# Attention softmax values: value products at four column positions of the array, and another order of work in the cross stage and the first two attention turns

## The edit

The value products use a 32-column operand (16 value columns and 16 count columns of a pair of heads) and write to 32 rows of a PSUM bank; four pairs (a "side") fill the 128 rows of one bank, at four column positions of the array, and the two sides fill two banks. They are issued in two blocks of eight, one for each side. Each side is copied out by ScalarE, turned to token rows by TensorE, and divided on VectorE; the result is turned back once and copied by ScalarE for the product with the output weights. On TensorE, ScalarE, VectorE and GpSimd the cross rows, queries, search and low parts come in another order. In the first two attention turns (`brief`) the next item's rows are turned, scaled and split before the present item's queries are normalised, and the load of `x` is split further. The diff is cut to its core:

```diff
 VW = 2 * XD
-HALF = DIM // 2
-VPAD = HALF - VW
-VALUES, COUNTS, VALUES_AGAIN = VPAD, VPAD + HALF, VPAD + 2 * HALF
-VCOLS = VALUES_AGAIN + HALF
+VCOLS = 2 * VW
+SIDE = XPAIRS // 2
...
+        def brief(i):
+
+            return i.reg is None and 0 <= i.off < 2
...
-        def den_ps():
-
-            return bank[:, 7, :]
+        def side_parts(side):
+
+            turned = side_ps[side].rearrange("p (k n) -> p k n", n=VCOLS)
+            return turned[:, :, 0:VW], turned[:, :, VW:VCOLS]
...
             load_weights(0, 0)
             sp.dma_start(X[:, GT:2 * GT, :], x_tok[:, GT:2 * GT, :]).then_inc(x_second, 16)
-            sp.dma_start(X[:, 2 * GT:TILES, :], x_tok[:, 2 * GT:TILES, :]).then_inc(x_rest, 16)
-            sp.dma_start(bo_rows[:], a["L0_attn_bo"].rearrange("(o l) d -> o (l d)", o=1).broadcast_to([P, DEPTH * DIM])).then_inc(x_rest, 16)
+            sp.dma_start(X[:, 2 * GT:3 * GT, :], x_tok[:, 2 * GT:3 * GT, :]).then_inc(x_third, 16)
+            sp.dma_start(bo_rows[:], a["L0_attn_bo"].rearrange("(o l) d -> o (l d)", o=1).broadcast_to([P, DEPTH * DIM])).then_inc(bo_in, 16)
+            sp.dma_start(X[:, 3 * GT:TILES, :], x_tok[:, 3 * GT:TILES, :]).then_inc(x_rest, 16)
...
-                if (i + 1).real:
+                if (i + 1).real and not brief(i - 1):
                     norm1(i + 1)
+                if brief(i):
+                    low(i + 1, y, y1_hi, y1_lo, s_y1hi, s_y1lo)
+                    norm1(i + 2)
...
-                if (i + 1).real:
+                if (i + 1).real and not brief(i):
                     low(i + 1, y, y1_hi, y1_lo, s_y1hi, s_y1lo)
...
-                if i.real:
+                if is_group(i, first_group + 1):
                     cross_ctx(i)
                 if (i + 1).real:
                     cross_rows(i + 1)
+                if i.real:
+                    cross_queries_low(i)
+                if (i + 1).real:
                     cross_norm_in(i + 1)
-                if i.real:
-                    cross_queries_low(i)
+                    cross_ctx(i + 1)
...
+                if brief(i):
+                    scaled(i + 1, y, turn_a, 0, s_t1, s_y1, y1_hi, s_y1hi)
+                if brief(n1):
+                    queries_out(n1)
...
-                if (i + 1).real:
+                if (i + 1).real and not brief(i):
                     if n2.real:
                         act.wait_ge(s_y2lo, n2.done())
                     scaled(i + 1, y, turn_a, 0, s_t1, s_y1, y1_hi, s_y1hi)
...
-            def cross_weights_out(n, upper):
-
-                sums, rows, weights = pair_sums[upper]
-                act.wait_ge(cx["pv"], n.done(XPAIRS, (1 + upper) * (XPAIRS // 2)))
-                if upper == 0 and (n - 1).real:
-                    act.wait_ge(cx["proj"], (n - 1).done())
-                act.activation(xo_raw[rows, :], sums[rows, :], ACT.Copy)
-                act.activation(xo_t[rows, :], sums[weights, :], ACT.Copy).then_inc(cx["den"], 1)
-            def cross_widen(n):
-
-                act.wait_ge(cx["rden"], n.done())
-                act.activation(den_wide[:].rearrange("p t (h d) -> p t h d", d=XD),
-                               den_rec[:].unsqueeze(3).to_broadcast([P, GT, XH, XD]), ACT.Copy).then_inc(cx["dwide"], 1)
+            def cross_sums_out(n, side):
+
+                act.wait_ge(cx["pv"], n.done(2, side + 1))
+                act.activation(sums_s[side][:], side_ps[side], ACT.Copy).then_inc(cx["sums"], 1)
+
+            def cross_xo_out(n):
+
+                act.wait_ge(cx["xot"], n.done())
+                act.activation(xo_t[:], side_ps[1], ACT.Copy).then_inc(cx["xoc"], 1)
 
             def cross_act(i):
-                if (i - 2).real:
-                    cross_weights_out(i - 2, 1)
                 if i.real:
                     cross_rows_out(i)
-                if is_group(i, first_group + 1):
+                    cross_queries_out(i)
+                    cross_queries_high(i)
                 if routes_first(i):
                     expert_rows(first_group)
                     expert_in_act(first_group, 0)
+                if (i - 2).real:
+                    cross_sums_out(i - 2, 1)
...
                     for p in range(XPAIRS):
 
                         act.wait_ge(cx["lt"], n.done(XPAIRS, p + 1))
-                        if p >= PROBS:
-                            act.wait_ge(cx["pv"], n.done(XPAIRS, p - PROBS + 1))
-                        elif (n - 1).real:
-                            act.wait_ge(cx["pv"], (n - 1).done(XPAIRS))
+                        if (n - 1).real:
+                            act.wait_ge(cx["pv"], (n - 1).done(2))
                         act.activation(prob_t[p % PROBS][:], bank[:, 2 + p % 4, :], ACT.Exp).then_inc(cx["exp"], 1)
                         if routes_first(i) and p == ROUTE_AT:
                             expert_in_act(first_group, 1)
+                if is_group(i, first_group + 1):
+                    stack_zeros(1)
+                if (i - 2).real and not is_group(i - 2, last_group):
+                    cross_xo_out(i - 2)
                 if i.real:
                     cross_blocks(i)
                 if n.real:
-                    cross_weights_out(n, 0)
+                    cross_sums_out(n, 0)
...
+                if brief(i):
+                    dve.wait_ge(*((x_third, 16) if i.off == 0 else (x_rest, 16)))
+                    stats1(i + 2)
...
+            def cross_divide(n, side):
+
+                dve.wait_ge(cx["st"], n.done(2, side + 1))
+                values, sums = side_parts(side)
+                dve.reciprocal(den_rec[:, side].rearrange("p (k m) -> p k m", m=2),
+                               sums.rearrange("p k (m d) -> p k m d", m=2)[:, :, :, 0]).then_inc(cx["rden"], 1)
+                dve.wait_ge(cx["rden"], n.done(2, side + 1))
+                for t in range(GT):
+                    heads = slice(t * SIDE * 2, (t + 1) * SIDE * 2)
+                    ins = dve.tensor_tensor(xo_tok[:, t, side, :].rearrange("p (q m d) -> p q m d", q=SIDE, m=2),
+                                            values[:, t * SIDE:(t + 1) * SIDE, :].rearrange("p q (m d) -> p q m d", m=2),
+                                            den_rec[:, side, heads].rearrange("p (q m) -> p q m", m=2).unsqueeze(3).to_broadcast([P, SIDE, 2, XD]),
+                                            ALU.mult)
+                ins.then_inc(cx["xo"], 1)
...
-                if n2.real:
-                    inverse(n2)
+                if i.real:
+                    cross_find(i)
...
+                if i.real:
+                    cross_find(i)
                 if n1.real:
                     dve.wait_ge(cx["hmaxhi"], n1.done())
                     low = hmax_t[HLOW:2 * HLOW, :]
...
+                if n2.real:
+                    cross_divide(n2, 0)
+                    cross_divide(n2, 1)
...
+                if brief(i):
+                    pe.wait_ge(s_kexp, i.done(GB))
+                    pe.wait_ge(s_hat1, (i + 1).done())
+                    turn_tiles(turn_a, hat1[(i + 1).slot(2)], s_t1)
+                if brief(n1):
+                    pe.wait_ge(s_qn, n1.done())
+                    turn_tiles(turn_b, qn, s_tq)
...
-            def weighted(n, p):
-
-                pe.wait_ge(cx["exp"], n.done(XPAIRS, p + 1))
-                upper, q = divmod(p, XPAIRS // 2)
-                sums, at = pair_sums[upper][0], (COUNTS if upper else VALUES) - VW * q
+            def weighted(n, side):
+
+                pe.wait_ge(cx["exp"], n.done(XPAIRS, SIDE * (side + 1)))
+                if side == 0:
+                    pe.wait_ge(cx["vals"], n.done())
+                    if (n - 1).real:
+                        pe.wait_ge(cx["xo"], (n - 1).done(2, 1))
                 for b in range(GB):
                     cols = slice(b * SEQ, (b + 1) * SEQ)
-                    ins = pe.matmul(sums[:, cols], vals[n.slot(2)][:, b, at:at + DIM], prob_t[p % PROBS][:, cols],
-                                    start=(q == 0 and b == 0), stop=(q == XPAIRS // 2 - 1), skip_group_check=True)
+                    for q in range(SIDE):
+                        ins = pe.matmul(side_ps[side][VCOLS * q:VCOLS * (q + 1), cols], vals[n.slot(2)][:, b, :],
+                                        prob_t[SIDE * side + q][:, cols], start=True, stop=True, skip_group_check=True)
                 ins.then_inc(cx["pv"], 1)
 
-            def turn_sums(n):
-
-                summed = fixed(pe, n.done(2))
+            def turn_sums(n, side):
+
+                copied = fixed(pe, n.done(2, side + 1))
                 pe.wait_ge(ident_ok, 1)
-                pe.wait_ge(cx["den"], summed)
+                pe.wait_ge(cx["sums"], copied)
                 for t in range(GT):
-                    ins = pe.transpose(den_ps()[:, t * P:(t + 1) * P], xo_t[:, t * P:(t + 1) * P], ident[:])
-                ins.then_inc(cx["dent"], 1)
...
+            def turn_xo(n):
+
+                divided = fixed(pe, n.done(2))
```

(149 more changed lines are left out.)

45 lines of the change are left out of this document (11 added, 34 removed).

## The computation

```python
# linear attention, six layers
xn = layernorm(x, ln1_w[i], ln1_b[i])
q, k, v = heads(xn @ wq[i]), heads(xn @ wk[i]), heads(xn @ wv[i])
context = einsum('bhnd,bhne->bhde', softmax(k, axis=-2), v)
x = merge(einsum('bhnd,bhde->bhne', softmax(q, axis=-1), context)) @ wo[i] + bo[i] + x
h = layernorm(x, ln2_w[i], ln2_b[i]) @ w1[i]
x = where(h >= 0, h, 0.01 * h) @ w2[i] + x

# cross attention, 16 heads of 8
qp = einsum('bld,ed->ble', q, Wq)
idx = argmax(einsum('bld,bmd->blm', qp, kv), axis=-1)      # one of 64 context rows for each token
mk, mv = split(einsum('bld,ed->ble', kv[idx], Wkv))        # 8 key and 8 value columns, shared by the heads
attn = softmax(einsum('bhld,bmd->bhlm', heads(qp), mk) / sqrt(8))
out = einsum('bld,ed->ble', merge(einsum('bhlm,bmd->bhld', attn, mv)), Wc)
```

## The kernel as it stood

| | before |
|---|---|
| median of three runs | 1149.29 us (1147.9 to 1150.81) |
| the profiled execution's own time | 1150.16 us |
| its span in the profile | 1147.9 us |
| mean granted TensorE clock | 0.99 |
| TensorE busy | 1094.6 us (95% of the span) |
| VectorE busy | 856.0 us (75%) |
| ScalarE busy | 696.2 us (61%) |
| GpSimd busy | 752.8 us (66%) |

### Profiler output for the unedited kernel

The page is one execution under the profiler, slowest core; times in us unless marked ns, Lnnn a source line. Parts: engine busy times, 40 slices in busy tenths (PEclk is TensorE's granted clock), DMA queues, the critical chain, the costliest instruction groups (busy, mean ns, idle before and its releaser), DMA issues.

```text
span 1147.9 us, 22452 instructions
## 1 busy us (share of the span) xinstructions
PE 1094.6 (95%) x7000; PEld 960.5 (84%) x7000; DVE 856.0 (75%) x2566; ACT 696.2 (61%) x1303; POOL 752.8 (66%) x811
## 2 busy tenths in 40 slices
PE   4899999999999999999999889999799999999997
PEld 3699999998999999999998778887678788877875
DVE  3788878877788878877877677776377777777776
ACT  3566666666666666766665555555466666666654
POOL 5778877877788778777876424552166566656665
PEclk9999999999999999999999899999899999999999
DMA  8400000010000000000000112111033334343432
GB/s 237 116 1 1 1 29 2 1 29 3 1 2 28 2 1 28 3 1 2 1 1 1 29 28 56 28 49 34 22 116 114 120 110 130 114 119 105 130 117 74
DMA packets 44186, 57.05 MB, mean 50 GB/s; under 512 B 6888, under 2 KB 20656, under 8 KB 44080
## 3 DMA queue, kind: packets, MB, share of 16 engines
q1 hardware_dynamic: 44080, 55.74, 16.2%
HBM read 46.80 MB, written 2.62 MB: 43 GB/s over the span
## 4 chain that ended last, share of the span: by engine, by line
PE 89%; DVE 4%; ACT 2%; POOL 2%; issue 2%; DMA 1%; SPq 0%; POOLq 0%; DVEq 0%; ACTq 0%
PE bank L1618 15%; PE bank L1787 15%; PE bank L1620 15%; PE bank L1619 15%; PE bank L1613 5%; PE bank L1774 4%; PE bank L1843 4%; PE bank L1760 4%; PE bank L1808 2%; PE bank L1752 2%; PE bank L1833 1%; PE bank L1829 1%; PE bank L1689 1%; POOL gated L885 1%; PE bank L1657 1%
## 5 line engine op out<-in xcount | busy, mean ns | idle before, releaser
L885 POOL TENSOR_TENSOR gated<-silu,spread 128x512 f32<-128x512 f32 x128 | 165.3, 1294 | 121.1 <-ACT silu L1148 105.1
L742 POOL TENSOR_TENSOR y_lo<-y,y_hi 128x512 fp32r<-128x512 f32 x96 | 123.2, 1283 | 117.3 <-ACT y_hi L941 117.3
L1787 PE MATMUL bank<-w,hid 128*128 128x128 f32 x1536 | 186.8, 275 | 1.2 <-DVE hid L1209 0.6
L1787 PEld LDWEIGHTS bank<-w,hid 128*128 128x128 f32 x1536 | 178.9, 192 | 2.4 <-DVE hid L1209 1.2
L948 ACT ACTIVATE leaky<-bank 128x512 f32<-128x512 f32 x192 | 115.1, 599 | 97.1 <-PE bank L1620 90.1
L1524 DVE TENSOR_TENSOR eh_lo<-bank,eh_hi 128x512 fp32r<-128x512 f32 x136 | 93.5, 688 | 65.4 <-ACT eh_hi L1138 64.8
L1209 DVE TENSOR_TENSOR hid<-bank,leaky 128x512 f32<-128x512 f32 x192 | 130.0, 680 | 4.8 <-ACT leaky L948 4.1
L1138 ACT ACTIVATE eh_hi<-bank 128x512 fp32r<-128x512 f32 x136 | 81.4, 598 | 70.4 <-DVE bank L1569 68.3
L939 ACT ACTIVATE y<-bank,ln_cols 128x512 f32<-128x512 f32 x96 | 75.3, 785 | 77.3 <-PE bank L1613 75.9
L1618 PE MATMUL bank<-y_hi,w_hi 128*128 128x512 f32 x240 | 105.0, 437 | 8.4 <-POOL y_lo L742 5.0
L1148 ACT ACTIVATE silu<-bank 128x512 f32<-128x512 f32 x136 | 81.1, 596 | 41.1 <-PE bank L1620 39.0
(11 more groups left out here) (263 smaller groups left out, 3111.8 us busy)
## 6 DMA issues: line engine op xcount, KB each, us to landing
spread<-comb_rows SPq DMA_DIRECT2D x256, 128.0 KB, 2.9
q_stack<-qp_hi SPq DMA_DIRECT2D x64, 64.0 KB, 2.0
q_stack<-qp_lo SPq DMA_DIRECT2D x32, 64.0 KB, 2.0
out_x<-final SPq DMA_DIRECT2D x7, 256.0 KB, 2.9
w_in<-in_L_attn_w SPq DMA_DIRECT2D x6, 256.0 KB, 2.6
w<-in_L_attn_w SPq DMA_DIRECT2D x6, 256.0 KB, 3.5
X<-in_x SPq DMA_DIRECT2D x2, 256.0 KB, 3.4
ctx_rows<-in_ctx SPq DMA_DIRECT2D x1, 512.0 KB, 11.4
```

The lines of the kernel that those rows point to most:

```text
L742: pool.tensor_tensor(lo[:], y[:], hi[:].bitcast(F32), ALU.subtract).then_inc(s_lo, 1)
L885: pool.tensor_tensor(gated[:, at, :], silu[:, at, :], spread[:, p % SPREADS, :], ALU.mult).then_inc(mx["gated"], 1)
L1787: ins = pe.matmul(res_ps[:, t, :], hid[:, c, t * P:(t + 1) * P], w_2[par(n3)][:, c, :], start=(c == 0), stop=(c == FC - 1))
```

## Timing with the edit

Faster: a run takes 1.0% less time than it did.

| | before | after |
|---|---|---|
| median | 1148.60 us (1147.58 to 1150.81, 4 runs) | 1136.82 us (1135.46 to 1138.64, 4 runs) |
| span in the profile | 1147.9 us | 1135.9 us |
| mean granted TensorE clock | 0.99 | 0.984 |
| TensorE busy | 1094.6 us | 1067.4 us |
| VectorE busy | 856.0 us | 866.4 us |

The ratio is 0.9895, with a 95% interval from 0.988 to 0.9909: 11.8 us faster, where 26 were forecast. By the two traces the first maxima of the cross stage start 2.0 us earlier (659.75 to 657.73), the routing weights behind the cross stage 10.1 us earlier (824.22 to 814.13), and the end lies 11.9 us earlier. So about 8 of the 12 us come from the cross stage, 2.0 from what lies ahead of it and 1.8 from the experts behind it, for which no run looks for the cause.

What follows compares the result with a forecast made beforehand. TensorE was taken to bound the cross stage; 2.5 to 2.7 us a group over eight groups, about 21, plus 5 at the start: 1149.3 - 21 - 5 = 1123 us, range 1112 to 1146.

Steps and rivals of the forecast that it cites:

- The main cause of the gain: Cross stage, TensorE: value products at four column positions overlap in halves, 6.9 us a group to about 3.5, gaining 3.4.
- That leaves 2.5 to 2.7 us a group.: Cross stage: net gain a group after the added costs, about 21 us over eight groups.
- 0.4 for transposes: Cross stage, TensorE: twelve transposes replace eight, so 0.4 us a group comes back.
- an exposed copy: Cross stage: output-weight product waits for a ScalarE copy queued behind eight exponentials, about 0.5 us exposed.
- VectorE's added work: Cross stage: small multiplies against one large one give VectorE about 0.6 us more, an estimate.
- full overlap: Cross stage: if all four positions overlap, VectorE's order and maxima-to-exponentials chain hold turns near 16.5 us; time about 1116.
- The first attention turns: Start: y_lo and scaled rows first take qn out of the chain, about 2.5 us in each of two turns: 5 us.
- The rival that the change would be slower: Cross stage: positions do not overlap, costing about 1.3 us a group; time about 1154; chance of slower 0.10.

Runs made afterwards that it cites:

- the cross part alone: The changed kernel with the part on the first two attention turns undone (order and split load of x as before): 1136.61 us, ratio 0.989 to before.

## Review

### Why the prediction was half right

**The main cause of the gain held, and was larger than forecast.** The prediction let the four column positions overlap in halves: 6.9 us of value products a group to 3.5. They overlap all four: 1.0 us for each of two blocks, so 4.9 us less of TensorE's time, and this is what made the kernel faster. With all products at one position, which leaves three quarters of the sums uncomputed, a block took 3.64 us instead of 1.07, a turn 23.72 us instead of 18.81, and the kernel 1166.5 us instead of 1136.8. The Trainium skill, "TensorE: Matmul & The Clock Gate", Part 3, gives a measured speedup of 2.38 times for three column tiles packed together. This case shows more with one tile more: the measured 3.64 to 1.07 is 3.4 times for four, in f32 with two instructions a product.

**The failed step: "That leaves 2.5 to 2.7 us a group."** It took the 3.4 us that it saw freed on TensorE, less small costs, as microseconds of the turn: 3.4 less 0.4 for transposes and 0.5 for an exposed copy is 2.5, and less VectorE's 0.6 too it would have been 1.9. A turn shrank by 1.1 us (19.95 to 18.81), from 4.9 us freed. The cross stage so gave about 8 us where 21 were forecast, and the kernel 11.8 where 26 were. TensorE's busy time fell by 2.9 us a turn (19.1 to 16.2) and its idle time rose from 0.8 to 2.6. What ends a turn now is not TensorE's work but two paths of nearly one length:

- The residual. Output product, residual and statistics (1.17 + 0.70 + 0.89 us and the rest) stand ahead of the next group's maxima on VectorE, and the output product waits for ScalarE's copy, itself behind the block of products. Turning the result back ahead of that block took 0.72 us off the turn (18.09 us; the kernel at 1134.3 us).
- VectorE's way to the keys. The chain of waits closed one turn of five through the keys, and four of five with the residual's path shortened. With VectorE's multiplies done twice, 1.05 us more work a group, four of five closed there too, a turn grew by 1.25 us and the kernel to 1145.1 us; the clock fell with it (0.98 to 0.93 over these turns), and what is its share of the 1.25 stays open. Part of that way is time lost to GpSimd: two small key operations took 0.70 and 1.02 us, and 0.29 us once GpSimd was made to wait. With the turn back ahead and GpSimd waiting, a turn took 17.72 us and the kernel 1129.5 us, clear of the 1136.8 of the change.

**VectorE's added work was sized too low.** The prediction put it at 0.6 us a group. VectorE is busy 16.4 us of a turn on the mean of five, against 14.9 before: 1.5 more. The new divide (on each of two sides a reciprocal of 0.36 us and four multiplies in 0.62) is about 0.7 us dearer than the old inversion and multiply, and the key operations held by GpSimd take about 1.1 us more in four of the five turns. A copy of the maxima beside GpSimd takes 0.27 to 1.28 us in these turns, where it took 0.20 before. One operation of the search, 0.69 to 1.19 us before, is back at 0.69. With 16.4 us of work in strict order, the turn of 16.5 us that the prediction gave for full overlap left VectorE no time to wait for the other engines.

**The first attention turns: 5 us forecast, 2.3 measured alone, none on top of the cross part.** The order did what was said: y_lo now stands at 19.72 and qn at 24.33, so qn left the chain, and the first finished item lies 2.7 us earlier (59.55 to 56.86). But TensorE, busy in only 0.54 of the 2 us from 18 to 20, was then granted the lower of its two levels, and ran 20 to 28 us at 0.50 to 0.67; eight products at 20.67 took 2.09 us, where the same eight took 1.17 before. The kernel with all value products at one position has the same early order and stayed at the full clock there: its first finished item lies 4.9 us earlier (54.68), so in that one run, where the clock held, the order gave the forecast size, against a kernel of before that itself ran 26.5 to 29.9 us at the lower level. What the prediction lacked is the clock. Alone the part gave 1147.73 us against 1150.04, a ratio of 0.9983. In the whole change a low-clock stretch at the hand-over to the cross stage swallowed most of it in the profiled run: the last 32 products before it took 5.76 us instead of 3.84.

**The clock as a term was left out.** Before, no stretch from 656 to 800 us was below full clock. After, TensorE waits more, and stretches near 676 to 680 and 749 to 755 were granted 0.59 and 0.72; the turn with most of the second took 19.32 us, against 18.49 for one at full clock. Over 664 to 800 us that is about 3.4 us of full clock lost, read from the granted clock. It is not the main cause: the kernel with the cross part alone ran all five turns at full clock and took 18.56 us a turn, also far above the 17.3 to 17.5 that the forecast comes to (19.95 less 2.5 to 2.7). That TensorE's new waits brought the lower level was not shown.

**The rival that the change would be slower did not occur**, since its condition, that the positions do not overlap, is refuted. With all products at one position the kernel took 1166.5 us, more than the 1154 given: a turn was 3.8 us longer than before (23.72 against 19.95), where the rival put 1.3.

### What to carry to other kernels

When one engine's work is cut by more than its slack to the next engine, forecast the new turn by walking the closed chain, from one turn's first wait to the next one's, in the new order of every engine, and not by subtracting. The paths that come next can be of nearly one length: taking one away then gives only the difference to the other, as the 0.72 us here for the turn back moved ahead. And an operation moved in GpSimd's program can lengthen VectorE's operations at another place, so look for forms whose duration differs from their own minimum and lay GpSimd's rows beside them.

### What the runs showed of the hardware

- Four column positions of the array run side by side also for f32 products of two instructions each: sixteen instructions of 128x256 took 1.07 us over four positions and 3.64 us at one. A load of the 32-column operand took 110 ns, of the 128-column one 190 ns.
- Small VectorE operations with two SBUF inputs stretch to the end of a GpSimd operation that runs beside them: 0.29 us to 0.70 and 1.02, ending about 0.15 us after GpSimd's end in both cases. The Trainium skill, "SBUF — State Buffer", "SBUF: two separate sides", states that such a VectorE operation and a GpSimd operation that reads SBUF exclude each other: whichever starts first has the ports that they share for its whole instruction. The traces with and without the added wait agree.
- An f32 copy on VectorE with one SBUF input stretches too: the copy of 128x64 maxima took 0.20 us with GpSimd idle and up to 1.28 us beside it (from 737.77 us in the changed kernel), ending 0.05 us after a GpSimd operation.
- The lower granted clock moves between kernels that differ by little. From 640 to 664 us the kernel of before and the changed kernel each show a stretch of it (0.59 and 0.57 over 648 to 656), and the kernels with either part alone none. A gain of 2 to 3 us ahead of such a place may or may not reach the end: the changed kernel reached the hand-over 3.9 us ahead of the cross part alone, and both took 1136.6 to 1136.8 us.
